# Loading the first list tiles of each edge stage during the table stage that precedes it

### What does this kernel compute?

```python
h = h @ emb_w + emb_b
for i in range(L):                                   # L = 4, width 128
    ef = jnp.concatenate([h[row], h[col], edge_attr], axis=1)
    ef = jax.nn.silu(ef @ edge_w1[i] + edge_b1[i])
    ef = jax.nn.silu(ef @ edge_w2[i] + edge_b2[i])
    ef = ef * edge_mask
    agg = jax.ops.segment_sum(ef, row, num_segments=n)
    nf = jnp.concatenate([h, agg], axis=1)
    nf = jax.nn.silu(nf @ node_w1[i] + node_b1[i])
    nf = nf @ node_w2[i] + node_b2[i]
    h = (h + nf) * node_mask
out = (h @ out_w + out_b) * node_mask
```

### What does the change do?

The four list loads of a set of four groups become a helper. The first two sets of each layer (groups 0 to 7) are issued by SyncE at the head of the table stage before it; in the edge stage the helper is called only for later groups. `places` and `nears` become one pair of buffers for all layers. No wait changes its count.

```diff
+        def second_near(h):
+            return U3 + h // 4
+
+        def lists_of_four(sp, n, h, f, places, nears, eat):
+            sp.dma_start(places[:, h:h + 4, :].rearrange("p g e -> p (g e)"),
+                         place_p[bass.ds(n * M3, 4 * M3), :].rearrange("(a t) p -> a (t p)", a=1).to_broadcast([P, 4 * GW])).then_inc(m_pl[f], 16)
+            sp.dma_start(nears[:, h:h + 4, :],
+                         near_p[bass.ds(n * M3, 4 * M3), 0:P].rearrange("(a g j) p -> a g j p", a=1, j=M3)[:, :, 2, :].to_broadcast([P, 4, P])).then_inc(m_pl[f], 16)
+            sp.dma_start(nears[:, second_near(h), :], near_p[bass.ds(n * M3 + 4 * M3 - 1, 1), P:2 * P].to_broadcast([P, P])).then_inc(m_pl[f], 16)
+            sp.dma_start(eat[0:36, h:h + 4, :].rearrange("r g (t p) -> r (g t) p", p=P),
+                         rows_36[bass.ds(n * M3, 4 * M3), :].rearrange("t (r p) -> r t p", p=P)).then_inc(m_eat[f], 16)
...
-                places = sb(f"places{layer}", [P, U3, GW], BF16, st)
-                nears = sb(f"nears{layer}", [P, U3 + 2, P], BF16, st)
...
                             if here(k, h, U3):
 
                                 sp.wait_ge(m_z1, g0 + n - U3 + 4)
-                            sp.dma_start(places[:, h:h + 4, :] ...
-                            sp.dma_start(nears[:, h:h + 4, :], ...
-                            sp.dma_start(nears[:, second_near(h), :], ...
-                            sp.dma_start(eat[0:36, h:h + 4, :] ...
+                                lists_of_four(sp, n, h, f, places, nears, eat)
                             blocks_of(k, h + 2)
...
             eat = sb("eat", [P, U3, GW], BF16, st)
+            places = sb("places", [P, U3, GW], BF16, st)
+            nears = sb("nears", [P, U3 + 2, P], BF16, st)
...
                     @block.sync
                     def _(sp):
                         if not last:
+                            for h in range(0, U3, 4):
+                                lists_of_four(sp, h, h, h // 4, places, nears, eat)
                             for b in range(NB):
                                 sp.wait_ge(u_split.sem, s_split + b + 1)
                                 sp.dma_start(p_tab[b * P:(b + 1) * P, :], ...
```

More of the change, by code:

```diff
@@ L1610, in blocks @@
                 return 2 + q % 2
-            def second_near(h):
-                return U3 + h // 4
             def moved(k, h, by):
```

### What does the profiler show before the change?

One profiled execution on the slowest core, in us unless ns is written; L12 is line 12 of the kernel. 1 busy time (PEld: TensorE's weight loads), 2 busy tenths in 40 slices (PEclk: granted clock), 3 DMA queues, 4 the chain that ended last, 5 costly groups with the idle time before them and its releaser, 6 DMA issues. The chain is left out here.

```text
span 8023.0 us, 238474 instructions
## 1 busy us (share of the span) xinstructions
PE 6184.7 (77%) x57068; PEld 5481.1 (68%) x57127; DVE 5138.2 (64%) x15271; ACT 2898.5 (36%) x8539; POOL 4941.4 (62%) x7127
## 2 busy tenths in 40 slices
PE   2222214776779998999899989999966667888998
PEld 1111112555569997999799979996765557887998
DVE  6333336877747775777677757775322227998998
ACT  3222211545434443444344434443333332223554
POOL 3777763756557776777677767774777773223554
PEclk7555556555579999999999999998555557998999
DMA  5000012434369997999799979995200002322322
GB/s 165 7 3 3 3 30 91 121 91 124 111 169 252 250 252 190 252 251 250 193 252 250 251 190 251 252 251 144 73 7 7 7 7 54 82 82 54 73 72 58
DMA packets 1386563, 1047.92 MB, mean 131 GB/s; under 512 B 512237, under 2 KB 1255947, under 8 KB 1385537
## 3 DMA queue, kind: packets, MB, share of 16 engines
q1 hardware_dynamic: 1010810, 713.02, 32.6%
q0 software_dynamic: 125312, 160.83, 8.8%
q10 hardware_dynamic: 250308, 172.51, 8.0%
HBM read 979.40 MB, written 73.99 MB: 131 GB/s over the span
## 5 line engine op out<-in xcount | busy, mean ns | idle before, releaser
L1646 POOL DMA_INDIRECT qg<-q_tab,qidx x2240 | 2129.6, 951 | 906.5 <-issue 653.4
L1194 PE MATMUL ps<-rhs_i,ohi 128*128 128x128 f32 (+2 forms) x8640 | 1214.8, 266 | 209.9 <-issue 197.6
L1194 PEld LDWEIGHTS ps<-rhs_i,ohi 128*128 128x128 f32 (+1 forms) x8640 | 999.9, 162 | 341.5 <-issue 281.5
L1787 ACT ACTIVATE h<-h 128x384 f32<-128x384 f32 x1120 | 586.9, 524 | 1656.4 <-DVE rim L1829 1444.6
L1160 POOL COPY near<-x 128x48 bf16 x2160 | 678.3, 353 | 772.2 <-PE ps L1183 433.7
L1825 DVE TENSOR_TENSOR h<-ps,b 128x384 f32<-128x384 f32 x1120 | 624.3, 557 | 785.5 <-PE ps L1734 702.2
L1345 POOL DMA_INDIRECT got_m<-y_tab,idx_m x832 | 829.8, 997 | 332.2 <-issue 249.2
L1734 PE MATMUL ps<-ohm,h 128*128 128x128 f32 x6720 | 1024.0, 289 | 0.8 <-issue 0.8
L408 POOL DMA_INDIRECT list_by_src<-ring,rpos x808 | 783.8, 970 | 332.1 <-issue 253.9
L1849 DVE TENSOR_SCALAR ohm<-iota_row,loc_p,w_p 128x128 f32<-128x128 f32 x3360 | 961.2, 364 | 0.0
L1725 PE MATMUL ps<-w,h 128*128 128x128 f32 x6720 | 936.5, 276 | 3.1 <-DVE rim L1829 3.1
(11 more groups left out here) (468 smaller groups left out, 9658.1 us busy)
## 6 DMA issues: line engine op xcount, KB each, us to landing
pb<-p_tab ACTq DMA_DIRECT2D x1680, 96.0 KB
pb<-p_tab SPq DMA_DIRECT2D x1680, 96.0 KB
places<-place_by_turn SPq DMA_DIRECT2D x280, 384.0 KB
places_i<-place_by_meeting SPq DMA_DIRECT2D x360, 256.0 KB, 3.3
places_i<-place_by_meeting SPq DMA_DIRECT2D x720, 128.0 KB, 2.9
qb<-q_tab SPq DMA_DIRECT2D x1400, 64.0 KB
qg<-q_tab,qidx POOLq DMA_INDIRECT x2240
nears<-near_by_turn SPq DMA_DIRECT2D x280, 128.0 KB
```

The lines of the kernel that those rows point to most:

```text
L1194: m = pe.matmul(ps[:, bass.ds(to[j], width)], ohi[:, h, j, :], rhs[:, h, j, 0:width], start=False, stop=True, skip_group_check=True)
L1646: pool.indirect_dma_start(qg[:, h, j, :], None, q_tab, IndirectOffsetOnAxis(ap=qidx[:, h, j:j + 1], axis=0)).then_inc(m_got[h], 16)
```

### What were the times without the change?

| | |
|---|---|
| time, median of 3 | 8023.24 us (8017.81 to 8023.46) |
| profiled execution | 8024.67 us, span 8023.0 us |
| PE busy | 6184.7 us (77%) |
| DVE busy | 5138.2 us (64%) |
| POOL busy | 4941.4 us (62%) |
| ACT busy | 2898.5 us (36%) |
| mean DMA rate | 131 GB/s |
| one issue of `places`, `nears`, `eat`, second `nears` | 384.0, 128.0, 108.0, 32.0 KB |

### What happened to the run time?

About level: a run takes 0.32% less time than it did.

The changed kernel takes 7998.68 us (median of 10 runs, 7990.76 to 8008.06), the kernel before beside it 8022.62 us (10 runs, 8017.81 to 8037.76): ratio 0.9968, 95% interval 0.9960 to 0.9976. That is 24 us or 0.3% less, against 26 us forecast. The profiled execution has a span of 7996.4 us (before: 8023.0).

What follows compares the result with a forecast made beforehand. TensorE was taken to bound an edge stage once it runs. Taking the lists off its head saves 6.5 us a layer, at no table-stage cost: 8023.2 - 26 = 7997 us, range 7989 to 8008.

Steps and rivals of the forecast that it cites:

- The edge stage is TensorE's once it runs, so a microsecond at its head is one of the total: At the edge stage's head: TensorE, busy 299.40 of 300 us mid-stage, bounds it, so time won there shortens the total.
- The lists are what the first matmul waits for: At the edge stage's head: TensorE idles 10.38 us until the attribute rows land, 40.8 us over four layers.
- Without them, group 0's blocks land at about 2301, 6.5 us a layer: At the edge stage's head: group 0's data land at about 2301, first matmul was at 2307.89; 6.5 us a layer.
- The 26 us of the sum: Saving at the heads of four edge stages, 6.5 us a layer, subtracted from 8023.2 us.
- No cost in the table stage: At the table stage's head: two list sets, 1.3 MB, take 5.2 us, through before SyncE's first store; no cost.
- The way to the other side: In the table stage lists delay stores 5.2 us a layer, edge stages start no sooner: 8044 us; slower had 0.03.

### Why was the prediction right?

- *The edge stage is TensorE's once it runs, so a microsecond at its head is one of the total.* Right. From the first real matmul on, the first layer's edge stage runs alike before and after: TensorE is busy for 726.87 and 727.02 us in 730.2 us of it. The heads, from an edge stage's first warm-up matmul (which needs no data) to its first real one, are 26.2 us shorter in the sum of four, the whole edge stages 23.8 us (3093.2 to 3069.4). The rival, that the gain is traffic taken out of a stage with a DMA share of 0.95, is refuted: with only the lists of groups 4 to 7 loaded early the kernel gained nothing (ratio to the kernel before 0.9996, interval 0.9987 to 1.0005); with only those of groups 0 to 3 it gained all (0.9970).
- *The lists are what the first matmul waits for.* Right, and this is the main cause of the result: TensorE's idle time before the first real matmul fell from 10.38 to 3.90 us in the first layer, since its lists had landed a stage earlier, and 6 us in each of four layers make the 24 us. It is shown by the runs with one half of the lists or the other loaded early, and by the one with the shared buffers alone (ratio 0.9998, no gain).
- *Without them, group 0's blocks land at about 2301, 6.5 us a layer.* The size came true: the first matmul ran at 2301.58 in place of 2307.89, 6.3 us sooner, and the four heads fell by 6.6 us on average. The 26 us of the sum became 23.8 us in the edge stages. The other 2.5 us are the scatter of one kernel: behind the heads the four edge stages took 3041 us before, and 3044 and 3041 us in two profiles of the changed kernel. How the forecast came to 2301 was in part luck. It took 1.0 MB, issued by 2297.7, at 251 GB/s; in the first layer the last load of group 0 was issued only at 2298.87, and up to the first matmul 1.3 MB moved at 199 GB/s. Bytes weighed less than this: with six of ScalarE's loads (576 KB, 2.3 us by the forecast's rate) kept out of the way the head fell by only 0.4 to 1.1 us. Issuing, which the forecast gave no price, weighed more: with group 0's loads issued by two engines in place of one, the last left 1.1 to 1.3 us sooner and the head fell by 1.4 to 2.0 us.
- *No cost in the table stage.* Right, though the transfer was undersized: 5.2 us was forecast, by the edge stage's rate, and the lists were through 8 us after the stage's begin, with the engines busy for some 6.5 us. The first store still left 5 us later, 13.3 us into the stage as before. The three table stages between the edge stages were 134.2 us before and 133.9 us after, and with every list loaded twice edge and table stages together grew by only 1 to 4 us. The slack was there because of the place: with the lists issued behind the last store the gain shrank from 0.32% to 0.13%, mostly as SyncE's 3.84 us of issuing held up the next stage.
- *The way to the other side*, blocks and gathers that land as late as the lists did, did not come about: the first matmul, which waits for the blocks, ran 6.3 us sooner.

### What carries over to other kernels?

When a stage is bound by an engine that never waits in its middle, look at what that engine waits for at the stage's head: inputs that don't depend on the stage before can be loaded during it, at a point where the issuing engine has nothing else to do, and only those of the first groups matter. A row that names the last releaser doesn't price its removal: look for what lands second and third, and move all of them together. Before handing DMA issues to a computing engine, count its issue time, and the load of an activation table that may stand behind it, against that engine's first result.

### What did the runs show of the hardware?

- The issuing of DMAs is a cost of its own. In the changed kernel SyncE's five loads for group 0 span 3.45 us (2295.42 to 2298.87); splitting them over two issuing engines brought the first matmul 1.4 to 2.0 us forward (from 6.4 and 7.1 us after the stage's first warm-up matmul, in two profiles, to 5.0 us) with the same bytes; 1.1 to 1.3 us of this are the sooner end of the issuing. The Trainium skill, page "DMA: Bandwidth & Descriptors", section "Issuing engines are not separate DMA queues", says that issuing from several engines saves only the time to initiate a transfer, usually small beside the transfer. The traces agree that it is mostly issue time that was saved; at the head of a stage it was not small.
- The lists moved in their table stage, with nothing else but some instruction code (0.02 MB) on the queues, mostly at 77 to 408 GB/s by slices of 0.35 us, 1.3 MB in some 6.5 us, about 200 GB/s, below the 252 GB/s of the edge stage's mix.
- The SiLU table load took 1.28 us, and the SiLU followed 0.01 us behind its end (2303.31 + 1.28, then 2304.60). The Trainium skill, page "ScalarE: Activation LUTs", section "What ACT_TABLE_LOAD costs", gives 1283 ns for the load, which agrees, and a drain of 1380 ns more, which doesn't show here, neither behind the load nor ahead of it (it began 0.39 us after ScalarE's last DMA issue); ScalarE had done no computation for over 10 us.
